# Softmax denominators of four groups of units: one joint buffer and one reciprocal for each image, on eight cores

## The edit

The denominators of an image were gathered in two pairs of groups, (0, 2) and (1, 3): each pair was masked and added into `sums_of`, inverted in two halves, moved to the rows of the numerators by a shuffle, and multiplied into its two groups. Now each group keeps every second one of its 16 rows of denominators (the eight rows of a half of the heads' channels hold equal sums), so all four groups fit one 128x256 buffer. Groups 0 and 1 are added in slots 9 and 13 of their own turn, groups 2 and 3 in slots 0 and 4 of the next. One reciprocal, again in two halves, follows; each pair still has its shuffle, which now also copies each kept row to its neighbour, and its two products. Both divisions stand behind the fourth group, in slots 5 and 6 (4 and 5 in the turn of the last image and while emptying), where one was in slot 1 and the other in slot 5 (7).

```diff
-    out["low_rows"] = (p % 32 < HALF)[:, None]
-    out["high_rows"] = (p % 32 >= HALF)[:, None]
+    low, even = p % 32 < HALF, p % 2 == 0
+    out["sum_rows"] = np.stack([~low & even, ~low & ~even, low & even, low & ~even], 1)
...
-            def add_sums(i, pair):
-
-                dve.wait_ge(sm["au_ready"], NGRP * i + pair + 3)
-                a_, b_ = groups(pair)
-                st.then(v_.tensor_scalar(sums_of[:, :], att_u[:, a_], cs["high_rows"][:, 0:1], None, ALU.mult))
-                st.did(v_.scalar_tensor_tensor(sums_of[:, :], att_u[:, b_], cs["low_rows"][:, 0:1], sums_of[:, :], ALU.mult, ALU.add))
-
-            def invert_sums(i, pair, half):
+            def add_sums(i, e):
+
+                dve.wait_ge(sm["au_ready"], NGRP * i + e + 1)
+                st.settle()
+                group, rows = att_u[:, e * GRP * TOK:(e + 1) * GRP * TOK], cs["sum_rows"][:, e:e + 1]
+                if e == 0:
+                    free(dve, "att_ready", NGRP * i)
+                    st.did(v_.tensor_scalar(sums_of[:, :], group, rows, None, ALU.mult))
+                else:
+                    st.did(v_.scalar_tensor_tensor(sums_of[:, :], group, rows, sums_of[:, :], ALU.mult, ALU.add))
+
+            def invert_sums(i, half):
...
-                st.then(v_.stream_shuffle(sums_of[:, :], att_r[:, :], [(k + HALF) % 32 for k in range(32)]))
+                free(dve, "att_ready", NGRP * i + 2 * pair)
+                st.then(v_.stream_shuffle(sums_of[:, :], att_r[:, :], [(k + HALF) % 32 // 2 * 2 + pair for k in range(32)]))
...
-                run(side, 0, prev, lambda: add_sums(prev, 0))
-                run(last, 0, prev, lambda: invert_sums(prev, 0, 0))
-                run(last, 0, prev, lambda: invert_sums(prev, 0, 1))
-                run(last, 1, prev, lambda: divide(prev, 0))
-                run(side, 4, prev, lambda: add_sums(prev, 1))
-                run(last, at(5, 5, 7), prev, lambda: divide(prev, 1))
-                run(side, at(5, 5, 6), prev, lambda: invert_sums(prev, 1, 0))
-                run(side, at(5, 5, 7), prev, lambda: invert_sums(prev, 1, 1))
+                run(side, 9, cur, lambda: add_sums(cur, 0))
+                run(side, 13, cur, lambda: add_sums(cur, 1))
+                run(side, 0, prev, lambda: add_sums(prev, 2))
+                run(side, 4, prev, lambda: add_sums(prev, 3))
+                run(side, 4, prev, lambda: invert_sums(prev, 0))
+                run(side, at(5, 5, 4), prev, lambda: invert_sums(prev, 1))
+                run(last, at(5, 5, 4), prev, lambda: divide(prev, 0))
+                run(last, at(6, 6, 5), prev, lambda: divide(prev, 1))
```

More of the change, by code:

```diff
@@ L209 @@
     "weights": ("conv",),
-    "middle": ("pick", "sel", "fh", "wv", "b_v", "v_ones", "pos", "fh32", "fw", "even_head", "odd_head", "low_rows", "high_rows"),
+    "middle": ("pick", "sel", "fh", "wv", "b_v", "v_ones", "pos", "fh32", "fw", "even_head", "odd_head", "sum_rows"),
     "last": ("wa", "b_out", "re_rows", "im_rows", "amp_w", "amp_b", "pha_w", "pha_b", "inv_w", "inv_h", "wx"),
```

## What the kernel has to compute

```python
# x: 32 images of 64 x 64 x 32, f32
x = x + conv3x3(sign(gn(x)), sign(w))                  # binary 3x3 convolution
y = gn(x)
# channels 0..15: attention in 64 windows of 8x8 tokens, 4 heads of 4 channels
q, k, v = split(y[..., :16] @ w_qkv.T + b_qkv)
sim = (q * hc ** -0.5) @ k.T + pos_emb                 # 64 x 64 for each window and head
x1 = softmax(sim) @ v
# channels 16..31: 2D FFT, amplitude and phase scaled by channel, inverse FFT, abs
x2 = global_mixer(y[..., 16:])
x = x + concat(x1, x2) @ proj_w.T + proj_b
```

## The kernel as it stood

| | |
|---|---|
| time, median of 3 | 252.24 us (249.21 to 254.99) |
| profiled execution | 249.66 us, span of its slowest core 247.9 us (cores 243.0 to 247.9) |
| TensorE busy | 211.5 us, 85% |
| VectorE busy | 193.7 us, 78% |
| ScalarE busy | 159.5 us, 64% |
| GpSimd busy | 102.1 us, 41% |
| chain of waits | TensorE 39%, VectorE 22%, ScalarE 10%, issue 9%, DMA 6% |

### One profiled run, no edit

How to read it: one execution, slowest core, us unless ns; L and a number is a source line. 1 busy time by engine, 2 the same in 40 slices (tenths; PEclk the granted TensorE clock), 3 DMA queues, 4 the chain that set the end, 5 groups by cost and what they waited for, 6 DMA issues and landing times.

```text
span 247.9 us, 5721 instructions; the slowest of 8 cores (243.0 to 247.9 us)
## 1 busy us (share of the span) xinstructions
PE 211.5 (85%) x2187; PEld 157.2 (63%) x2187; DVE 193.7 (78%) x367; ACT 159.5 (64%) x287; POOL 102.1 (41%) x164
## 2 busy tenths in 40 slices
PE   5688798775999799999897999889997888999881
PEld 1424475364857678778565778668776766877651
DVE  1035597799278979999958899999788999977962
ACT  2237633687769568986662799856778796866500
POOL 0000052868808370598081266592763182340000
PEclk9559999799799799999999999999999999999998
DMA  5980168975999430120699431205995000004003
GB/s 93 264 271 0 42 146 229 228 156 136 264 215 211 80 42 3 45 86 4 207 226 212 123 39 45 88 4 178 218 214 158 3 0 1 3 0 89 3 0 85
DMA packets 24763, 27.33 MB, mean 110 GB/s; under 512 B 14048, under 2 KB 19552, under 8 KB 24736
## 3 DMA queue, kind: packets, MB, share of 16 engines
q1 hardware_dynamic: 24128, 26.51, 44.7%
q10 hardware_dynamic: 608, 0.46, 0.8%
HBM read 17.78 MB, written 9.18 MB: 109 GB/s over the span
## 4 chain that ended last, share of the span: by engine, by line
PE 39%; DVE 22%; ACT 10%; issue 9%; DMA 6%; SPq 2%; POOL 1%; DVEq 0%; POOLq 0%; ACTq 0%
PE t_ps L666 6%; PE s_ps L655 6%; DMA qk_op<-qk_rows 5%; DVE smax L1289 5%; PE o_ps L677 3%; PE a_ps L555 3%; PE a_ps L633 3%; DVE prob L1298 3%; PE a_ps L594 3%; ACT probT L901 2%; PE s_ps L658 2%; DVE att_r L1321 2%; DVE qk_blocks L1232 2%; PE a_ps L701 2%; PE a_ps L581 2%
## 5 line engine op out<-in xcount | busy, mean ns | idle before, releaser
L895 ACT ACTIVATE prob<-prob 128x512 f32<-128x512 f32 x64 | 40.4, 631 | 30.1 <-DVE prob L1298 29.7
L666 PE MATMUL t_ps<-c_ident,prob 128*128 128x128 f32 x256 | 40.3, 281 | 10.2 <-ACT probT L901 10.0
L1289 DVE TENSOR_REDUCE smax<-s_ps 128x8 f32<-128x512 f32 x64 | 43.4, 678 | 7.0 <-PE s_ps L658 6.8
L1298 DVE TENSOR_TENSOR prob<-s_ps,smax 128x512 f32<-128x512 f32 x64 | 44.2, 691 | 2.2
L655 PE MATMUL s_ps<-c_ident,c_middle 128*128 128x128 f32 x256 | 41.9, 287 | 3.0 <-DMA qk_op<-qk_rows 2.8
L901 ACT ACTIVATE probT<-t_ps 128x512 f32<-128x512 f32 x64 | 37.7, 590 | 10.0 <-PE t_ps L666 9.5
L655 PEld LDWEIGHTS s_ps<-c_ident,c_middle 128*128 128x128 f32 x256 | 28.7, 146 | 12.4 <-issue 6.8
L666 PEld LDWEIGHTS t_ps<-c_ident,prob 128*128 128x128 f32 x256 | 27.6, 144 | 13.4 <-issue 7.2
L677 PE MATMUL o_ps<-probT,v_op 128*32 128x128 f32 x512 | 27.2, 284 | 0.3 <-ACT probT L901 0.3
L658 PE MATMUL s_ps<-qk_op 96*128 96x128 bf16 x256 | 25.3, 221 | 0.0
L658 PEld LDWEIGHTS s_ps<-qk_op 96*128 96x128 bf16 x256 | 20.2, 99 | 0.8
(11 more groups left out here) (152 smaller groups left out, 412.0 us busy)
## 6 DMA issues: line engine op xcount, KB each, us to landing
qk_op<-qk_rows SPq DMA_DIRECT2D x24, 256.0 KB, 9.2
qk_rows<-qk_blocks SPq DMA_DIRECT2D x9, 512.0 KB, 3.1
qk_op<-qk_rows SPq DMA_DIRECT2D x6, 512.0 KB, 7.8
out<-out_sb SPq DMA_DIRECT2D x8, 256.0 KB, 7.4
xin<-x SPq DMA_DIRECT2D x6, 256.0 KB, 8.0
qk_op<-qk_rows SPq DMA_DIRECT2D x8, 192.0 KB, 6.2
qk_rows<-qk_blocks SPq DMA_DIRECT2D x3, 384.0 KB, 5.4
c_last<-in_last SPq DMA_DIRECT2D x1, 913.0 KB, 11.9
```

The source lines that it names most:

```text
L666: last = nc.tensor.transpose(t_ps[:, r * P:(r + 1) * P], prob[:, u % RING, r * P:(r + 1) * P], cs["ident"][:, :])
L895: a(prob[:, u % RING, :], prob[:, u % RING, :], ACT.Exp).then_inc(sm["prob_ready"], 1)
L1289: st.did(v_.tensor_reduce(smax[:, u % 2, :], seg, AX.X, ALU.max))
L1298: v_.tensor_tensor(prob[:, u % RING, :].rearrange("p (a j) -> p a j", j=TOK), seg, smax[:, b, :].unsqueeze(2).to_broadcast([P, 2 * R, TOK] ...
```

## Expected

The prediction took VectorE to bound the first halves of the turns of images 1 to 3 and TensorE the second halves. Its terms, 4.8 - 0.7 - 0.9 = 3.2 us less, gave 249.0 us, range 245.5 to 252.5.

## On the chip

Change in run time: +2.2%.

| | before | changed |
|---|---|---|
| median of the runs | 250.73 us (247.88 to 254.99, 4 runs) | 254.47 us (253.7 to 255.71, 4 runs) |
| ratio | | 1.0219, 95% interval 1.0177 to 1.0261 |
| span of the profiled cores | 243.0 to 247.9 us | 248.6 to 253.1 us |
| VectorE busy, slowest core | 193.7 us | 185.1 us |

A forecast was written before the change was run, and what follows sets the result against it.

The forecast's parts named there:

- Eight reciprocals go, 7.3 us of VectorE: All turns: eight of sixteen reciprocals of 914 ns are removed, two for each of four images, 7.3 us of VectorE.
- Each of three turns gets about 1.6 us shorter: Turns of images 1, 2, 3: VectorE's crowded first half loses 2.4 us, counted as 1.6 us each, 4.8 us.
- The work heaped into slots 4 to 6 can hold back scores: Slots 4 to 6 of three turns: heaped work can delay scores, so 1.6 us counted instead of 2.4 us each.
- Additions in slots 9 and 13, 0.7 us more: Turn of image 0 and second halves: additions of groups 0 and 1 now fall there, 0.7 us more in all.
- While emptying (behind the last group of the last image), 0.9 us more: Behind the last group: a 0.35 us masking product goes, a shuffle and products of 0.44 and 0.76 come: 0.9 us more.
- The way to a slower end: Before projection and next operand blocks: both divisions cost three turns about 1 us each beyond the reciprocals' gain; with emptying, 256 us.

## Review

### Why the prediction was wrong

**The main cause.** In the turn of the last image the change put an addition, both halves of the reciprocal, a shuffle and two products into one slot of VectorE. These 4.3 us in a row held back the subtraction that frees a score bank; TensorE stood idle for 2.69 us, and its granted clock then fell on all eight cores, from 1.00 to 0.50, the lower of its two levels (1.2 for 2.4 GHz). That turn grew from 45.5 to 49.3 us, up to 51.0 on the worst core, and the kernel by 2.19% (1.77 to 2.61). About 3.1 of the 3.8 us were waits and 0.7 the clock; on two cores the clock took 2.4. Spreading the same tasks over slots 4 to 7 left 0.99% (0.69 to 1.29). Making the heap alone in the kernel before, with its two pairs, cost 1.97% (1.12 to 2.82). Filling TensorE's stall with matmuls that nothing needs, the heap in place, kept the clock at 1.00 and left 1.19% (0.69 to 1.69). The rest of the loss is 1.0 us in the emptying, the stretch behind the last image's last group.

**Step by step.**

- *Eight reciprocals go, 7.3 us of VectorE.* Right: the group fell from 14.0 to 7.3 us, 6.7 us less, and VectorE's work from 193.7 to 185.1.
- *Each of three turns gets about 1.6 us shorter, since VectorE has no idle time in their first halves.* Wrong, and the forecast's whole gain hung on it; this was the step that failed. A busy engine was taken for the one that sets the pace, and a wait of TensorE for ScalarE, 1.07 us beside a pair of reciprocals, for one for VectorE; it was still 1.04 us in the changed kernel. In slots 0 to 3 ScalarE is nearly as full (operand copies, an arctangent between two table loads of 1.28 us) and so is TensorE: in the turn of image 2, VectorE's work there fell from 11.8 to 8.5 us of 12 while TensorE did 11.0 us both times, and the stretch shrank by 0.25 us. In the turns of images 1 and 3 it did not shrink. With the first pair's reciprocals, 7.2 us, simply taken out of the kernel before and nothing moved, the time stayed (ratio 1.0007, 0.9964 to 1.005), and each turn gained 0.2 to 0.3 us.
- *The work heaped into slots 4 to 6 can hold back scores, a deduction of 0.8 us for each turn.* The mechanism was named, but sized as an average over three turns. In the turns of images 1 and 2 the halves of the reciprocal stand in two slots, and the turns grew by 0.3 us each (in that of image 2, slots 0 to 3 gave 0.25 us and slots 4 to 7 took 0.4). In the turn of image 3 the diff sets both halves and the first division into slot 4, and that turn lost 3.8 us. The slot table of that turn was read, but the chain inside one slot was not added up against what TensorE has in hand: two score banks.
- *The clock* was in no term. The stall's second price, 0.7 us on six cores and 2.4 us on two, was missed; in the kernel's time, that of its slowest core, filling the stall gave back 1.0% (0.35 to 1.65), 0.9 to 4.1 us.
- *Additions in slots 9 and 13, 0.7 us more.* Too much: in the turn of image 3, from the matmuls ahead of the projection to the last `att_u`, core 2 took 22.7 us in both kernels (213.47 to 236.20 before, 217.85 to 240.56 changed), though the changed one has both additions inside. The turn of image 0 did not grow.
- *While emptying (behind the last group of the last image), 0.9 us more.* Right: 7.52 us for 6.54. The chain there is now addition, reciprocals, and two shuffles with their products instead of one:

```profile
241.08 0.48 DVE L1318 SCALAR_TENSOR_TENSOR sums_of<-att_u,c_middle,sums_of 128x256 f32<-128x256 f32 x1
241.60 1.77 DVE L1325 RECIPROCAL att_r<-sums_of 128x128 f32<-128x128 f32 x2
...
243.88 0.76 DVE L1336 TENSOR_TENSOR att<-att_u,sums_of 128x256 f32<-128x256 f32 x2
...
244.78 0.44 DVE L1331 STREAM_SHUFFLE sums_of<-att_r 128x256 f32<-128x256 f32 x1
245.25 0.76 DVE L1336 TENSOR_TENSOR att<-att_u,sums_of 128x256 f32<-128x256 f32 x2
```

- *The way to a slower end: about 1 us lost in each of three turns beyond what the reciprocals give back.* The direction came true, and 256 us is near the measured 254.47, but by luck: it stood 3.8 us over the 252.24 us it was reckoned from, where the measured ratio comes to some 5.5 us, and nearly all of the loss sits in one turn and the emptying. A kernel slower by over 2% was given 4 chances in 100; whether the measured 2.19% (1.77 to 2.61) lies over 2% is not settled.

**Slot 1 had been nearly free.** The first division in slot 1 cost little where it was: without it, slots 0 to 3 took 12.48 us for 12.75 in the turn of image 2 and no less in the turns of images 1 and 3. Moving only it to slot 4 of the kernel before, with every reciprocal kept, cost 1.15% (0.38 to 1.91), of which the emptying took 1.2 us, the turn of image 3 0.65 us and that of image 1 0.4 us. So joining the buffers, which forces both divisions behind the last group, gives up this cheap place for reciprocals that cost little as well.

**What stays open.** With the heap spread, the turn of image 3 is 1.4 us longer than before; the late division explains 0.65, and 0.8 us were not parted. Which engine sets slots 0 to 3, ScalarE or TensorE, no run shows. Of the 0.3 us that the turn of image 2 grew, the late division by itself explains 0.16.

### What to carry to other kernels

An engine without idle time is not yet the one that sets the pace: look whether the others are as full in the same stretch, and what would wait last if its work were gone. When tasks are moved between slots, add up the longest row of work between two steps of the main loop and compare it with the buffers that the other engine has in hand (two score banks here); 4.3 us in one slot cost more than 7.3 us saved in all. A join that makes early work wait for the last part gives away the places where that early work cost little, and puts what must follow the last part at the end of the program (1.0 us here).

### What the runs showed of the hardware

A single stall of TensorE can be paid twice. Behind idle times of 2.69 us (the changed kernel) and 2.04 to 3.36 us (the heap alone in the kernel before) the granted clock fell to its lower level on all eight cores of both, and the matmuls behind took 1.11 for 0.66 us; with ten matmuls on ones in the gap, and with the heap spread, it stayed at 1.00 there on every core. The fall does not hit all cores alike: in the changed kernel the mean granted clock from 206 to 218 us was 0.72 on cores 0 and 1 and 0.86 on the other six, and the time is that of the slowest. Shorter waits are less certain: TensorE's wait of 1.2 to 1.3 us in slots 0 to 3 of image 3's turn stands on 28 cores of the seven profiles, and on 7 of them the clock fell behind it. The Trainium skill, "TensorE: Matmul & The Clock Gate", Part 1, describes this gate as one whose "default state is throttled, and activity releases the throttle", with 1.2 and 2.4 GHz as its two levels; the stretches at 0.50 and at 1.00 here agree.

An addition of VectorE that took 0.48 us alone took 1.36 us at the head of the heap, beside a GpSimd operation on SBUF that had started 0.26 us ahead of it (204.85 to 206.18) and ended 0.29 us before it, on core 2:

```profile
204.85 1.33 POOL L1092 TENSOR_TENSOR arg<-arg,sq 128x544 f32<-128x544 f32 x1
```

So 0.9 of the heap's 4.3 us came from what it coincided with. The kernel before paid as much: the masking product that stood there took 1.36 us as well, where it took 0.35 while emptying, so this is no part of the 2.5 us by which the row of work grew. The Trainium skill, "SBUF — State Buffer", "SBUF: two separate sides", has VectorE and GpSimd share one pair of ports as an exclusive lock, which whichever starts first keeps for its whole instruction; it counts a VectorE operation with two inputs in SBUF, as this addition is, against a GpSimd operation that reads SBUF. This row agrees, and so do the products, with two such inputs, that grew from 1.44 to 2.79 us when the reciprocals ahead of them were taken out: they then met two GpSimd operations in a row, of 2.13 and 1.10 us.
